# Four-head attention cores: key tiles weighed in pairs instead of singly

**Trace summary.** One profiled execution on the slowest core, in us unless ns is written; L12 is line 12 of the kernel. 1 busy time (PEld: TensorE's weight loads), 2 busy tenths in 40 slices (PEclk: granted clock), 3 DMA queues, 4 the chain that ended last, 5 costly groups with the idle time before them and its releaser, 6 DMA issues. The chain is left out here.

```text
span 8342.5 us, 111322 instructions
## 1 busy us (share of the span) xinstructions
PE 6443.1 (77%) x37957; PEld 3325.0 (40%) x37957; DVE 4865.8 (58%) x11504; ACT 3507.5 (42%) x8218; POOL 1128.0 (14%) x1625
## 2 busy tenths in 40 slices
PE   4797876968778687778768787697876969678786
PEld 1243443434434344334434443343443434434443
DVE  2485654856457554676447664385645756467654
ACT  1254522735236352454425453364432735246342
POOL 0011101110022101111011110111101210111101
PEclk9888876978779787788878887798877978689787
DMA  2120013001030001200012001200013001020001
GB/s 51 39 49 1 16 34 69 17 2 30 20 70 17 16 22 33 58 9 16 21 37 56 7 16 35 62 24 1 16 35 69 17 12 25 24 64 12 16 21 36
DMA packets 239827, 245.21 MB, mean 29 GB/s; under 512 B 75228, under 2 KB 184096, under 8 KB 239040
## 3 DMA queue, kind: packets, MB, share of 16 engines
q1 hardware_dynamic: 229984, 221.70, 11.6%
q10 hardware_dynamic: 9216, 15.77, 0.7%
HBM read 158.74 MB, written 77.24 MB: 28 GB/s over the span
## 5 line engine op out<-in xcount | busy, mean ns | idle before, releaser
L832 DVE TENSOR_REDUCE partmax<-PS 114x1 f32<-114x342 f32 x5760 | 2620.2, 505 | 707.9 <-PE PS L706 559.1
L795 ACT ACTIVATE P<-PS 114x342 f32<-114x342 f32 x4192 | 1627.1, 460 | 1291.7 <-PE PS L726 882.7
L706 PE MATMUL PS<-k_pair,q_pair 96*114 96x342 bf16 (+1 forms) x1584 | 621.5, 439 | 357.8 <-PEq L52 219.8
L742 PE MATMUL PS<-P,vv 114*32 114x342 f32 x8384 | 825.1, 469 | 0.0
L795 ACT ACTIVATE gates<-PS 114x342 f32<-114x342 f32 x1424 | 553.3, 461 | 204.8 <-PE PS L726 174.5
L706 PE MATMUL PS<-FB 96*114 96x342 bf16 (+1 forms) x1584 | 540.9, 358 | 12.7 <-DVE partmax L832 11.8
L706 PEld LDWEIGHTS PS<-k_pair,q_pair 96*114 96x114 bf16 (+1 forms) x1584 | 248.9, 158 | 706.4 <-DVE partmax L832 328.1
L726 PE MATMUL PS<-q_pair,k_pair 99*114 99x342 bf16 (+1 forms) x1584 | 502.0, 327 | 0.0
L706 PE MATMUL PS<-tmp 96*114 96x342 bf16 (+1 forms) x1296 | 481.7, 409 | 18.2 <-DVE partmax L832 14.9
L1538 PE MATMUL PS<-ident,xn 114*64 114x114 f32 x432 | 92.1, 397 | 501.8 <-DVE xn L1525 501.8
L726 PE MATMUL PS<-FB 99*114 99x342 bf16 (+1 forms) x1584 | 461.6, 323 | 8.1 <-ACT P L795 4.1
(11 more groups left out here) (474 smaller groups left out, 11120.9 us busy)
## 6 DMA issues: line engine op xcount, KB each, us to landing
P<-scr_w SPq DMA_DIRECT2D x384, 171.0 KB, 3.3
scr_qa<-parts SPq DMA_DIRECT2D x16, 384.8 KB, 5.9
scr_ka<-P SPq DMA_DIRECT2D x16, 384.8 KB, 7.0
scr_qa<-parts SPq DMA_DIRECT2D x24, 256.5 KB, 8.9
scr_ka<-P SPq DMA_DIRECT2D x24, 256.5 KB, 8.4
q_pair<-scr_qa SPq DMA_DIRECT2D x32, 192.4 KB, 3.8
tmp<-scr_qa SPq DMA_DIRECT2D x32, 192.4 KB, 5.2
scr_qa<-parts SPq DMA_DIRECT2D x8, 769.5 KB, 9.8
```

The lines of the kernel that those rows point to most:

```text
L706: last = nc.tensor.matmul(o[:, 0:CW], q[0:rows_a, t // 3, PT * (t % 3):PT * (t % 3) + PT], chunk(k[0:rows_a], kc), start=True, stop=not (m ...
L742: last = nc.tensor.matmul(accumulator(s, u), vv[:, j, 32 * v:32 * v + 32], ring(m, u), start=(j == 0), stop=(j == n_keys(stages[s][1]) - 1))
L795: nc.scalar.activation(ring(m, u), PS[0:PT, n % 3, 0:CW], ACT.Exp).then_inc(raised, 1)
L832: nc.vector.tensor_reduce(part[:, s % 2, row_of(u), t % 3, kc:kc + 1], PS[0:PT, 3 + n % 3, 0:CW], AX.X, ALU.max).then_inc(taken, 1)
```

**Timings so far.**

| | value |
|---|---|
| median of 3 runs | 8354.54 us |
| profiled execution | 8343.99 us, span 8342.5 us |
| TensorE matmul busy | 6443.1 us (77%), 37957 instructions |
| TensorE weight load busy | 3325.0 us (40%) |
| VectorE busy | 4865.8 us (58%) |
| ScalarE busy | 3507.5 us (42%) |
| GpSimd busy | 1128.0 us (14%) |
| mean granted TensorE clock | 0.822 of full speed |

**Computes.**

```python
# differential: 16 score maps of depth 16, 8 value heads of width 32
dots = jnp.einsum('bhid,bhjd->bhij', q, k)          # h = 16
attn = jax.nn.softmax(dots, axis=-1).reshape(b, H, 2, n, n)
attn = attn[:, :, 0] - lam * attn[:, :, 1]
out = jnp.einsum('bhij,bhjd->bhid', attn, v)
...
# relative: 8 heads of depth 8, with a bias by position
attn = jnp.einsum('bnhd,bmhd->bhnm', q * scale, k)
attn = jax.nn.softmax(attn + bias[None], axis=-1)
out = jnp.einsum('bhnm,bmhd->bnhd', attn, v)
```

**Change tried.** The argument `keys_each` goes from 1 to 2 in two of the three calls of `stacked_attention`. It is used in one place, the list `ends` of points at which TensorE weighs what has been collected.

```diff
-            stacked_attention(16, 16, scr_qa, scr_ka, False, 31, True, False, False, 1, buffers, wide_tiles[0:18], 12, combine, (root, operands_of))
+            stacked_attention(16, 16, scr_qa, scr_ka, False, 31, True, False, False, 2, buffers, wide_tiles[0:18], 12, combine, (root, operands_of))
...
-            stacked_attention(8, 8, scr_qb, scr_kb, False, 9, False, False, True, 1, buffers, wide_tiles[0:18], 6, combine)
+            stacked_attention(8, 8, scr_qb, scr_kb, False, 9, False, False, True, 2, buffers, wide_tiles[0:18], 6, combine)
```

**After the run.** Run time went up by 1.4%.

The changed kernel takes 8465.74 us (median of 4 runs, 8463.83 to 8473.46) against 8351.83 us before: ratio 1.0144, 95% interval 1.0129 to 1.0158, about 114 us slower. The profiled execution took 8463.83 us with a span of 8462.4 us.

What follows compares the result with a forecast made beforehand. The prediction took a loop between TensorE and VectorE to bound the two cores. A stage would take 20.40 us against 18.90, cut to 1.35 us more, 195 us over 144 stages: 8550 us, range 8430 to 8650.

Steps and rivals of the forecast that it cites:

- its first reason: In both cores, three banks of scores can't carry VectorE over the longer block of weighing; 1.5 us a stage longer.
- the outcome to which I gave 0.06: For the whole kernel, that the change leaves the time the same; chance 0.06, against slower 0.81 and faster 0.13.
- The mechanism of a plain pair: Between weighings TensorE advances one tile per maximum, 0.445 us, as three score banks can't carry VectorE over the longer block.
- Its price: Two units with one weighing of two tiles at their end take 4.50 us, where two units took 4.20.
- The order of the intervals: A stage has intervals of 3, 2, 2 and 2 units with weighings of 2, 2, 2 and 3 tiles: 20.40 us.
- The cut from 1.5 to 1.35 us a stage: Where VectorE works longer per tile, combining, part of the block hides: 1.35 us a stage, 195 us in all.
- full clock from a stretch of before: VectorE is busy 44.03 of 50 us with the combining in it, at full clock.
- the same price on all 144 stages: Every one of 144 stages grows alike: 1.5 us each, 216 us; after the cut 1.35 us each, 195 us.

**Why the prediction was right in its direction and not in its parts.**

I forecast 8550 us (8430 to 8650), slower; measured was 8465.74, 114 us over the kernel before. The direction and its first reason held; the size came from other parts than I had summed, and that it fell into the range is in part luck (below). If a change of under 2% is called the same, the measured 1.4% is the outcome to which I gave 0.06, though two fifths of my own range lie there.

The main cause of the measured 114 us is the last block of each stage. With a stage's weighings ending at its key tiles 2, 4, 6 and 9, the last three tiles are left unweighed through the late stretch of a stage in which VectorE, beside its maxima, combines the sums of the stage before. There VectorE sets the pace (before the change it was busy 5.90 of 6.14 us with two weighings in that time) and TensorE has time to spare, in which weighing costs little; the change takes the weighing out of it and pays it behind it, as a block of three, which in half of the middle stages of the differential core ran at half clock (3.54 us, where the same block took 1.86 at full clock). With that block alone split (weighings ending at the key tiles 2, 4, 6, 8 and 9) the kernel took 8348.82 us, 1.0020 of the time before on its chip, where the change takes 1.0144. That holds for the differential core; in the relative core, whose combining is shorter, the split took back only 0.84 of 2.69 us an image.

Point by point:

- The mechanism of a plain pair was right. I argued that three score banks can't carry VectorE over a longer weighing, because between weighings TensorE may only advance one tile per maximum. The pair showed just these waits, and with maxima and exponentials over half the columns, so that nothing held TensorE back in a plain pair, pairs became 134 us faster than single tiles (7925.39 us against 8059.82).
- Its price was too high. I took 4.50 us for a pair against 4.20; it measured 4.37. The step from one maximum to the next is 0.42 us in a run of eight and not 0.445 (1.78 us for four contains the first one's full length), and the second tile adds 0.58 us to a weighing and not 0.62. A pair thus costs 0.17 us more than two units, not 0.30. The four pairs of the kernel with the split block cost 0.16 us a stage of the differential core in all, so most of that was hidden; by what was not tested.
- The order of the intervals was wrong. I matched the interval of three units (a unit is one key tile of four heads) with a weighing of two tiles and the block of three with an interval of two units. In the trace three units without a weighing (from 583.20 to 590.55) precede the block of three, and in the last two of them, and on into the block, VectorE combines. The sum over plain units doesn't feel this; the slack of TensorE does.
- The cut from 1.5 to 1.35 us a stage, for work that hides behind the combining, was too small for the block at full clock: stages without a clock fall grew by only 0.5 us (20.91 to 21.40).
- I read full clock from a stretch of before and kept it for after. That was the step that failed outright: in half of the middle stages of the differential core the clock's fall adds up to 1.65 us (21.40 and 23.05 in the first image). Useless matmuls put into the slack ended the alternation: all 64 middle stages 21.69 or 21.70 us at full clock. With the block of three moved to the stage's beginning, and two units of the combining still without a weighing, the falls stayed: 20 of 64 stages were long, and the kernel took 8455.01 us.
- I put the same price on all 144 stages. They aren't all in that loop: in the last two stages of each core VectorE has run out of maxima to take, and where the clock did not fall there the intervals that end with them grew by 0.1 to 0.4 us only (17.20 to 17.56 and 16.02 to 16.12 in the relative core).

So the middle stages' 1.3 us on average (20.91 to about 22.2) came near the 1.35 that I forecast, but as 0.16 for the pairs, 0.33 for the block at full clock (21.40 less 21.07) and about 0.8 for the clock. That is the luck: 0.8 us in 64 stages is some 50 us, and without the falls, which I hadn't forecast, the kernel would by this estimate have taken about 8415 us, under my range. The relative core, without any fall, lost only 2.69 us an image over five intervals, 0.54 a stage, against 1.35; with the last stages, and with some 10 us less outside the measured intervals, that makes 114 and not 195 us.

On the clock the Trainium skill, page "TensorE: Matmul & The Clock Gate", section "A second HAM failure mode: psum-queue depth-cycling", tells of a measured kernel in which TensorE paused often between groups of matmuls and went to and fro between its two clock levels. The trace agrees in kind: a granted clock of 0.52 and 1.00 in the blocks of two successive stages, behind a stretch in which each pair of score matmuls waited for a maximum. Why it is half of the stages and not each, no run here shows; the next stage had the same slack (TensorE busy 2.98 of 3.97 us ahead of both blocks) and kept its clock.

**What to carry to other kernels.**

Work of a stalled engine that can be done at any time belongs into the stretch where another engine sets the pace; batching it to save switches takes it out of there, so look where each batch lands before counting what it saves. A saving of the issuing engine is only worth what the buffers between it and its readers let it use: work out whether they cover the longer block. And when an engine is given idle gaps ahead of a dense block, read its granted clock after the change, in windows as short as the block.

**What the runs showed of the hardware that was not expected.**

- TensorE's granted clock fell from 1.00 (566 to 567 us) to 0.50 (568 to 570 us) behind a stretch in which its records show it busy 2.98 of 3.97 us; ahead of the block that ran at 1.00 it was busy 2.98 of 3.97 us as well.
- 16 useless matmuls a stage, put where VectorE set the pace, shortened the differential core from 234.22 to 230.39 us an image.
- One change from score matmuls to weighing and back cost about 0.26 us of TensorE's time: two units of 2.03 us against a pair of 3.80, with maxima and exponentials over half the columns.
